# One program for attention and experts: the joints between its parts removed, row numbers kept as int32, and each batch's last addition and LayerNorm run between the routed blocks

### Which function is being tuned?

```python
x = L0_attn_x                                        # (8, 512, 128)
x = _layernorm(x + _L0_attn_ref(x, w_qkv, b_qkv, w_out, b_out), axis=-1)   # x1
# _L0_ffn_ref(x, ...), xf = x as (4096, 128)
gates = jax.nn.sigmoid(xf @ Wg)
vals, idx = jax.lax.top_k(gates, 2)
vals = vals / vals.sum(axis=-1, keepdims=True)
w = jnp.zeros((T, E), x.dtype).at[jnp.arange(T)[:, None], idx].add(vals)
shared = jax.nn.silu(xf @ Ws1) * (xf @ Ws3) @ Ws2
h = jax.nn.silu(jnp.einsum('td,edf->tef', xf, We1)) * jnp.einsum('td,edf->tef', xf, We3)
routed = jnp.einsum('tef,efd,te->td', h, We2, w)
out = (shared + routed) / 3
x = _layernorm(x + out, axis=-1)
```

### What does the change do?

The three blocks become one, in which each engine runs the attention's and then the experts' instructions. The number of a result row is kept as int32 in the row itself (`bitcast`), so the conversion before each indirect DMA goes. SyncE now loads block n+8 once the results of block n have been stored. The final part goes: in group k, SyncE loads the result rows of batch k - 2 after the group's last block and stores batch k - 3; VectorE adds batch k - 2 (both additions) ahead of its work on the group's block 6, and takes its statistics ahead of block 7; their mean and variance follow at the start of group k + 1, then GpSimd's four instructions, and ScalarE normalizes ahead of block 4. The groups 0 to 2 and 8 to 10 are written out, the others are a loop. The final additions no longer use TensorE. The rows for pairs (`yb`) and sums (`z`) have two buffers, of which the second is for the last batch alone.

```diff
@@ -475,10 +474,10 @@
             need(pool, scattered, CLEARED + 16 * NCH * TOP_K * b)
             for j in range(TOP_K):
                 pool.tensor_copy(rows[:, :, j, 0:D], x1[:]).then_inc(rows_done, 1)
-            need(pool, ids_done, b + 1)
-            pool.tensor_copy(rows[:, :, :, D], ids[:]).then_inc(rows_done, 1)
+            need(pool, ids_done, b)
+            pool.tensor_copy(rows[:, :, :, D].bitcast(I32), ids_i[:]).then_inc(rows_done, 1)
             need(pool, rows_done, 3 * (b + 1))
-            pool.tensor_scalar(ids[:], ids[:], float(NCH * P * TOP_K), None, ALU.add).then_inc(ids_done, 1)
+            pool.tensor_scalar(ids_i[:], ids_i[:], NCH * P * TOP_K, None, ALU.add).then_inc(ids_done, 1)

         def scatter_rows(pool, b, tiles):

...
@@ -691,11 +690,8 @@
             dve.tensor_tensor(ebT_low[:, b % 2, :], xT_bank, ebT_high[:, b % 2, :].bitcast(F32), ALU.subtract) \
                .then_inc(xT_low_done, 1)

-        part = ExitStack()
-        attention = part.enter_context(nc.Block())
-
...
@@ -1061,6 +1056,10 @@
         BESIDE = {0: ("counts", "valsT"), 1: ("oT",), 2: ("proj",), 7: ("x1T",), 8: ("gate",)}
         COUNT_AT, OWNER_AT = 16, 24
         STAGE_OF = {"counts": 1, "valsT": 1, "oT": 1, "proj": 2, "x1T": 3, "gate": 3}
+
+        yb = prob[:, 0].rearrange("p h c t -> p (h c t)")[:, TILES * D:TILES * D + 2 * 4 * TOP_K * D] \
+            .rearrange("p (b c j d) -> p b c j d", b=2, c=4, j=TOP_K)
+        y2_rows = y2_dram[1:1 + TOP_K * TILES * P, :].rearrange("(b p c j) d -> b p (c j d)", p=P, c=NCH, j=TOP_K)

         STEPS = 4 * B
         G = SLOTS // NBUF
...
@@ -1086,8 +1085,22 @@
         gT_copied = sem("gT_copied")
         y_ready = sem("y_ready")
         y_done = sem("y_done")
-        yrow_done = sem("yrow_done")
...
@@ -1095,11 +1108,16 @@
                 for r in range(NBUF):
                     block(k, r)

-            group(0)
-            with eng.Fori(1, G - 1) as k:
+            for k in range(3):
                 group(k)
-            group(G - 1)
-            group(G)
+            with eng.Fori(3, G - 1) as k:
+                group(k)
+            for k in range(G - 1, G + 2):
+                group(k)
+
+        def ends_batch(k, back):
+
+            return not isinstance(k, int) or 0 <= k - back < B

         def exists(k, r, back=0):
             return not isinstance(k, int) or 0 <= NBUF * k + r - back < SLOTS
@@ -1108,11 +1126,9 @@
         hT = scoreA[:].rearrange("p a b x -> p (a b) x")
         ys_bank = scoreB[:, 1]

-        part = ExitStack()
-        moe = part.enter_context(nc.Block())
-
-        @moe.gpsimd
-        def _(pool):
+
+        def moe_gpsimd(pool):
+            pool.wait_ge(pv_done, QUADS)
             pool.iota(block_no_i[:], pattern=[[0, 1]], base=0, channel_multiplier=1).then_inc(late_const, 1)
             pool.memset(turn[:], 1.0).then_inc(late_const, 1)
             pool.wait_ge(late_const, 2)
@@ -1123,24 +1139,33 @@
             copy_rows(pool, B - 1)
             scatter_rows(pool, B - 1, range(NCH))

+            def final_deviation(n):
+
+                need(pool, fmv_done, 4 * n + 4)
+                need(pool, norm_done, n)
+                pool.tensor_scalar(fve[:], fmv[:, :, 1], EPS, None, ALU.add).then_inc(fve_done, 1)
+                pool.tensor_scalar(fneg[:], fmv[:, :, 0], -1.0, None, ALU.mult).then_inc(fve_done, 1)
+                need(pool, fve_done, 2 * (n + 1))
+                pool.tensor_tensor(frs[:], fve[:], half[:], ALU.pow).then_inc(frs_done, 1)
+                need(pool, frs_done, n + 1)
+                pool.tensor_tensor(fmr[:], fneg[:], frs[:], ALU.mult).then_inc(fmr_done, 1)
+
             def block(k, r):
                 n = NBUF * k + r
+                if r == 0 and ends_batch(k, 3):
+                    final_deviation(k - 3)
                 if not exists(k, r):
                     return

                 need(pool, block_loaded[r], 16 * (k + 1))
-                need(pool, y_stored[r], 16 * k)
-                pool.tensor_copy(yrow_i[:, r:r + 1], eb[:, r, D:D + 1]).then_inc(yrow_done, 1)
-                need(pool, yrow_done, n + 1)
                 need(pool, y_done, n + 1)
-                pool.indirect_dma_start(y2_dram, bass.IndirectOffsetOnAxis(ap=yrow_i[:, r:r + 1], axis=0),
+                pool.indirect_dma_start(y2_dram, bass.IndirectOffsetOnAxis(ap=eb[:, r, D:D + 1].bitcast(I32), axis=0),
                                         yo[:, r, :], None, bounds_check=TOP_K * TILES * P, oob_is_err=False) \
                     .then_inc(y_stored[r], 16)

             run_blocks(pool, block)

-        @moe.sync
-        def _(sp):
+        def moe_sync(sp):

             store_x1(sp, B)
             sp.wait_ge(x1_stored, 64 * B)
@@ -1148,20 +1173,37 @@

             sp.wait_ge(scattered, CLEARED + 16 * TILES * TOP_K)

+            def load_pairs(n):
+
+                if not last(n):
+                    need(sp, pair_done, n)
+                sp.dma_start(yb[:, last(n)].rearrange("p c j d -> p (c j d)"),
+                             y2_rows[n] if isinstance(n, int) else y2_rows[bass.ds(n, 1)].rearrange("b p x -> (b p) x")) \
+                  .then_inc(yb_loaded[last(n)], 16)
+
+            def store_out(n):
+
+                need(sp, norm_done, n + 1)
+                sp.dma_start(out_rows[n] if isinstance(n, int) else out_rows[bass.ds(n, 1)].rearrange("b p x -> (b p) x"),
+                             z[:, last(n)].rearrange("p c d -> p (c d)")).then_inc(out_stored[last(n)], 16)
+
             def block(k, r):
                 n = NBUF * k + r
-                if not exists(k, r):
-                    return
-
-                need(sp, ebT_ready, n - NBUF + 1)
-                need(sp, y_done, n - NBUF + 1)
-                need(sp, yrow_done, n - NBUF + 1)
-                sp.dma_start(eb[:, r, :], slots_dram[bass.ds(n * P, P), :]).then_inc(block_loaded[r], 16)
+                if exists(k, r) or k == G:
+                    need(sp, y_stored[r], 16 * k)
+                if exists(k, r):
+                    sp.dma_start(eb[:, r, :], slots_dram[bass.ds(n * P, P), :]).then_inc(block_loaded[r], 16)
+
+                if r == NBUF - 1 and ends_batch(k, 2):
+                    load_pairs(k - 2)
+                if r == NBUF - 1 and ends_batch(k, 3):
+                    store_out(k - 3)

             run_blocks(sp, block)
-
-        @moe.vector
-        def _(dve):
+            sp.wait_ge(out_stored[0], 16 * (B - 1))
+            sp.wait_ge(out_stored[1], 16)
+
+        def moe_vector(dve):
...
@@ -1237,8 +1279,42 @@
             ebT_lows(0, 0)
             ebT_lows(1, 1)

+            def add_pair(n):
+
+                to = z[:, last(n)]
+                if last(n):
+                    dve.wait_ge(yb_loaded[1], 16)
+                else:
+                    need(dve, yb_loaded[0], 16 * (n + 1))
+                    need(dve, out_stored[0], 16 * n)
+                pairs = yb[:, last(n)]
+                dve.tensor_tensor(to, pairs[:, :, 0, :], pairs[:, :, 1, :], ALU.add).then_inc(pair_done, 1)
+                dve.wait_ge(pair_done, n + 1)
+                dve.tensor_tensor(to, to, xsum[:, n] if isinstance(n, int) else
+                                  xsum[:, bass.ds(n, 1)].rearrange("p b c d -> p (b c) d"), ALU.add).then_inc(z_done, 1)
+
+            def final_statistics(n):
+                dve.wait_ge(z_done, n + 1)
+                for c in range(4):
+                    dve.bn_stats(fst[:, c, :], z[:, last(n), c, :]).then_inc(fstats_done, 1)
+
+            def final_mean(n):
+                dve.wait_ge(fstats_done, 4 * n + 4)
+                need(dve, fmr_done, n)
+                dve.sem_inc(passed, 1)
+                for c in range(4):
+                    dve.bn_aggr(fmv[:, c, :], fst[:, c, :]).then_inc(fmv_done, 1)
+
+            dve.wait_ge(sum_done, B)
+
             def block(k, r):
                 n = NBUF * k + r
+                if r == 0 and ends_batch(k, 3):
+                    final_mean(k - 3)
+                if r == NBUF - 2 and ends_batch(k, 2):
+                    add_pair(k - 2)
+                if r == NBUF - 1 and ends_batch(k, 2):
+                    final_statistics(k - 2)
                 if exists(k, r):
                     dve.wait_ge(silu_done, n + 1)
                     need(dve, gT_ready, n - 1)
@@ -1253,8 +1329,7 @@

             run_blocks(dve, block)

-        @moe.scalar
-        def _(act):
+        def moe_scalar(act):
             for n in range(STEPS):
                 b, c = n // 4, n % 4
                 if c % 2 == 0:
@@ -1276,8 +1351,17 @@
             ebT_highs(0, 0)
             ebT_highs(1, 1)

+            def final_normalize(n):
+                need(act, fmr_done, n + 1)
+                for c in range(4):
+                    at = z[:, last(n), c, :]
+                    ins = act.activation(at, at, ACT.Identity, scale=frs[:, c:c + 1], bias=fmr[:, c:c + 1])
+                ins.then_inc(norm_done, 1)
+
```

(105 more changed lines are left out.)

### What does the profiler show before the change?

How to read it: one execution, slowest core, us unless ns; L and a number is a source line. 1 busy time by engine, 2 the same in 40 slices (tenths; PEclk the granted TensorE clock), 3 DMA queues, 4 the chain that set the end, 5 groups by cost and what they waited for, 6 DMA issues and landing times. The chain is left out here.

```text
span 752.8 us, 17081 instructions
## 1 busy us (share of the span) xinstructions
PE 671.8 (89%) x4621; PEld 322.5 (43%) x4622; DVE 542.0 (72%) x1201; ACT 433.5 (58%) x973; POOL 286.4 (38%) x491
## 2 busy tenths in 40 slices
PE   2899999999999999999999999889989888888334
PEld 1232334334343333333333332328877666666211
DVE  4967777889979979979979989756856444545125
ACT  1066677676767667767667776744325444544106
POOL 2133132223434333343352352242435555555506
PEclk9999999999999999999999999999999999999758
DMA  4357776543342342343243241050122222222044
GB/s 79 78 131 153 151 146 114 107 96 68 74 106 53 66 112 60 55 113 70 48 102 90 46 88 55 3 152 22 40 58 66 63 62 62 63 63 58 13 168 168
DMA packets 161848, 62.57 MB, mean 83 GB/s; under 512 B 110586, under 2 KB 155516, under 8 KB 161808
## 3 DMA queue, kind: packets, MB, share of 16 engines
q1 hardware_dynamic: 154112, 48.55, 29.2%
q0 software_dynamic: 5648, 13.26, 6.0%
q10 hardware_dynamic: 2048, 0.27, 0.3%
HBM read 38.04 MB, written 24.26 MB: 83 GB/s over the span
## 5 line engine op out<-in xcount | busy, mean ns | idle before, releaser
L923 DVE TENSOR_REDUCE mx<-scoreA 128x2 f32<-128x1024 f32 x256 | 305.7, 1220 | 66.7 <-PE scoreA L980 64.2
L889 ACT ACTIVATE prob<-scoreB 128x512 f32<-128x512 f32 x512 | 279.3, 600 | 115.9 <-PE scoreB L994 111.4
L980 PE MATMUL scoreA<-ks,qs 72*128 72x512 bf16 x512 | 205.2, 408 | 12.2 <-DMA ks<-parts_dram 9.6
L994 PE MATMUL scoreB<-qs,ks 74*128 74x512 bf16 x512 | 200.3, 394 | 6.3 <-ACT prob L889 3.0
L1014 PE MATMUL pvp<-prob,v 128*32 128x512 f32 x1024 | 138.1, 612 | 0.8 <-ACT pv_sb L881 0.8
L980 PEld LDWEIGHTS scoreA<-ks,qs 72*128 72x128 bf16 x512 | 50.9, 102 | 152.8 <-DVE mx L923 73.6
L1136 POOL DMA_INDIRECT y_dram<-prob x72 | 70.2, 975 | 72.8 <-ACT prob L1290 58.2
L814 POOL CAST parts<-qk 128x256 bf16<-128x256 f32 x32 | 12.6, 395 | 214.0 <-ACT v_raw L563 195.2
L994 PEld LDWEIGHTS scoreB<-qs,ks 74*128 74x128 bf16 x512 | 49.7, 98 | 101.9 <-ACT prob L889 79.7
L488 POOL DMA_INDIRECT slots_dram<-rows,slot_i x64 | 63.3, 989 | 27.2 <-issue 17.7
L1245 DVE TENSOR_TENSOR prob<-scoreA,prob 128x256 f32<-128x256 f32 x72 | 30.6, 425 | 46.3 <-ACT prob L1284 46.3
(11 more groups left out here) (177 smaller groups left out, 911.4 us busy)
## 6 DMA issues: line engine op xcount, KB each, us to landing
qs<-parts_dram SPq DMA_DIRECT2D x96, 96.0 KB
parts_dram<-parts SPq DMA_DIRECT2D x32, 192.0 KB, 3.7
slots_dram<-blank POOLq DMA_DIRECT2D x9, 520.0 KB
prob<-slots_dram SPq DMA_DIRECT2D x72, 65.0 KB, 1.8
ks<-parts_dram SPq DMA_DIRECT2D x64, 64.0 KB
prob<-y_dram SPq DMA_DIRECT2D x8, 512.0 KB, 4.4
ks<-parts_dram SPq DMA_DIRECT2D x32, 96.0 KB
xin<-in_L_attn_x SPq DMA_DIRECT2D x32, 64.0 KB, 2.1
```

The lines of the kernel that those rows point to most:

```text
L889: act.activation(prob[:, i % 2, j, 2 * u + c, :], scoreB[:, c], ACT.Exp, scale=SCALE).then_inc(exp_done, 1)
L923: dve.tensor_reduce(mx[:, i % 2, at // 2, at % 2 * 2:at % 2 * 2 + 2], scoreA[:, at % 2], AX.X, ALU.max).then_inc(max_done, 1)
L980: ins = pe.matmul(scoreA[:, at % 2, c], qs[0:KR, st, j, qc * P:(qc + 1) * P], ks[0:KR, st, j, :], start=True, stop=True)
L994: pe.matmul(scoreB[:, c], ks[0:KM, i, j, kc * P:(kc + 1) * P], qs[0:KM, i, j, :], start=True, stop=True).then_inc(b_ready, 1)
```

### What were the times without the change?

| | before |
|---|---|
| median of 3 runs | 753.06 us (752.21 to 755.68) |
| span of the profiled execution | 752.8 us |
| PE busy | 671.8 us (89%), 4621 instructions |
| DVE busy | 542.0 us (72%), 1201 |
| ACT busy | 433.5 us (58%), 973 |
| POOL busy | 286.4 us (38%), 491 |
| mean granted TensorE clock | 0.973 |
| DMA | 62.57 MB, mean 83 GB/s |

### What happened to the run time?

The edit saved 4.9% of the run time.

The changed kernel takes 718.26 us (median of 4 runs, 716.92 to 719.39) against 753.02 us of the kernel before on the same chip: a ratio of 0.9513, 95% interval 0.9478 to 0.9549. That is 35 us less.

A forecast was written before the change was run, and what follows sets the result against it. The prediction took the routed blocks and what follows them to decide. With the blocks even, 31 us off after the last turn and 1.5 at the joint after attention, 753 - 31 - 1.5 = 720.5 us, range 708 to 733.

The forecast's parts named there:

- the tail: From TensorE's last block turn to the kernel's end: 24 us with only the last batch left, 31 us less.
- what the cast costs a block: Routed blocks: without GpSimd's cast TensorE saves some 0.2 us for each of 72 blocks, 14 us less.
- what the interleaved work costs: Routed blocks: added VectorE and ScalarE work costs 1.5 to 2 us for each of 7 groups, 12 us in all.
- an even result: Routed blocks: cast saving and added work roughly cancel, from 8 us better to 14 us worse.
- the start: Ahead of the routed blocks: removing the joint after attention gives 1 to 2 us, entered as 1.5 in the sum.
- The cause that the prediction gave first place: After the last turn: only the last batch is left to sum and normalize, 31 us less.
- the joint after attention: Between attention and the experts' part: making the blocks one gives 1 to 2 us.
- The fear of the loads: Routed blocks: a batch's 4 to 5 us load of result rows may delay the block loads behind it.

### Why was the forecast right, and which of its steps were not?

**The main cause.** Casting 128 row numbers on GpSimd ahead of each scatter set the pace of the 72 routed blocks. With that cast removed and nothing else changed but the wait that let a block's buffer be loaded again, the kernel went to 0.9507 (0.9490 to 0.9523) of its time, the same as the whole change (0.9513). With a copy of the same size put back into the changed kernel the ratio was 0.9926 (751.28 against 756.14 us); at most 9 of the 33 us that the copy cost went with a lower granted clock of TensorE. The cast itself was 0.20 us; the price was the late start of the scatter behind it, 0.95 us after the cast's end in the groups of the loop. With the scatter's 0.97 us GpSimd needed 2.12 us a block, 17.0 us for eight, and that is what a group of eight blocks took in the whole ring (load, turn, matmuls, scaling, scatter), since a block's load waits for the cast eight blocks before. Each scatter started about 7 us after its result was ready. Without the cast it starts 0.8 to 0.9 us after its result, eight blocks take 12.7 us, and TensorE is busy for 92.5 of 93 us.

**Right: the forecast of 720.5 us, range 708 to 733.** Measured were 718.26. That it lies so near is in part luck: two of its terms were off by 15 and 7.5 us, and two more by 3, and they offset each other in part, as the next paragraphs show.

**Right but for 3 us: the tail.** The prediction counted 24 us from the last turn (TensorE's turning of a block, its first step there) to the end, 31 less than before. The trace has 26.4 against 54.6 us, 28.1 less. It counted 6 us from the last turn to the last scatter and there are 8.6. From there to the load it counted 4 us and there are 2.2; the load took 3.2 us instead of 5. The additions, statistics, GpSimd's and ScalarE's work took about what it said. For the store it counted 2.5 us, as in the kernel before; from the end of the last normalization to the end there are 5.8, because the DRAIN of GpSimd, of 7.5 us, now ends last.

**Wrong in size: what the cast costs a block.** The prediction read TensorE's idle time before a turn, 0.2 to 0.4 us, and put down 0.2 us a block, 14 us. The kernel with int32 row numbers alone went from 140.9 to 111.9 us for its turns, 0.41 us for each interval, 29 us. In steady groups it was 17.0 us for eight blocks before and 12.7 after, 0.55 us a block. The idle time directly before the turn is only one of the waits: with GpSimd late, the other waits of the ring lengthen too. In 110 us of the kernel before (580 to 690 us) VectorE waited 36.5 us for silu and 18.8 us for the high half, ScalarE 30.7 us for h; in 105 us of the kernel with int32 alone (575 to 680 us) these were 25.5, 2.6 and 20.0 us. Of the 14.6 us between last turn and last scatter another 7 went with the cast.

**Wrong in size: what the interleaved work costs.** The prediction put down 12 us. With the sums at the end the turns took 111.9 us, and 113.2 in the program of one block; with the sums between the blocks they took 131.4 us: 18 to 19.5 us. The gain was 15 us too small and the loss 7.5 us too small in the prediction, and the 2 us between its 14 and its 12 it rounded to nothing. Together that leaves the routed blocks 9.5 us shorter where an even result was forecast, 1.5 us outside its bounds for this stage, 8 us better to 14 us worse. The total came out close because against these 9.5 us the tail and the start fell short by 3 and 3.5 us.

**The cause that the prediction gave first place is not the one that pays.** It gave the tail 31 of its 32.5 us. Moving the sums between the blocks does shorten what follows the last turn, from 47.4 us (int32 alone) to 26.4, 21 us. Of these, 5.3 us come with the single block, which has 42.1 us with all sums at the end. So the interleaving itself takes 15.7 us off the tail and puts 18.2 us on the blocks. With int32 row numbers and no joints, but all sums at the end, the kernel had a ratio of 0.9451 (0.9429 to 0.9472), below the full change; the two were timed on different chips, and their intervals are 0.0006 apart.

**Wrong: the joint after attention.** The prediction gave it 1 to 2 us. No gain shows there: the first turn starts at 557.3 us with the joints and at 558.6 us without them, all else equal. The joint ahead of the final part was inside the prediction's tail. Without it the first load of the sums starts 2.2 us after the last scatter's start, with it 8.7, but the kernel takes only 3.4 us less. The joint's time is the DRAIN of GpSimd, 8.5 us long; in one block a DRAIN of 7.5 us comes at the end of the program and takes back 3.3 us there. The turns of the changed kernel begin 2.1 us later than before; six kernels, all with the same attention part in one program, begin them between 556.2 and 560.0 us, so this is read as variation from run to run, with one trace for each; that it is no effect of the change is not shown.

**The fear of the loads was unfounded.** The 512 KB load of a batch was said to delay the block loads behind it. Without seven of these loads the turns took 131.0 us instead of 131.4.

**Why the 18 to 19.5 us are lost is settled in part.** In each steady group two of eight intervals carry most of it, 3.57 and 2.47 us where int32 alone has 1.56 and 1.51. The first is ScalarE's: it waits 0.9 us for GpSimd and normalizes for 1.65 us ahead of a silu. Behind two of these gaps, in which TensorE stood for about 2 us, its granted clock was 0.50 for some 4 us; that is 3.4 us of its work at most. With GpSimd's and ScalarE's work left out this interval is 1.59 us, but the next two grow to 3.59 and 2.96, as VectorE then waits for the batch before to be stored (11.6 us in five waits). With VectorE's work left out, but not its waits, the turns still took 128.9 us. No one of these waits is the cause alone, and how the loss divides between them stays open. Whether a different placement would remove them was not tried.

**What the scatter's busy time means.** By the Trainium skill, "Perfetto Trace Analysis", section "DMA Instruction — SWDGE (GPSIMD)", the profiled time of such an instruction ends when its descriptors are made, not when the data has moved. The trace agrees: the scatter is busy for 0.98 us, and its data lands a median of 2.3 us after issue. The Trainium skill, "DMA: Bandwidth & Descriptors", section "Anatomy of one DMA — SWDGE (gpsimd) path", gives 2.0 us plus the bytes over 436,000 as the time of one; for 64 KB that is an estimate of 2.15 us, against 2.1 us as the shortest and 2.3 us as the median in the trace.

### What carries over to other kernels?

When an engine that looks half idle runs behind at the end of a pipelined stage (here five scatters after the last matmul), its period sets the pace: add up instruction, wait and instruction over one pass of its loop (0.20 + 0.95 + 0.97 us), not its busy time, and compare with the period of the stage (here 17.0 us for eight blocks, the same). Take the waits from the middle of the stage: in its last group, outside the loop, the same wait was 0.78 us. Once that limit is gone, work put between the blocks is no longer free: time it against the same work at the end, with the other improvements in both. Test a change of several parts one part at a time, because a right total can hide that one part gave everything and another gave nothing. After a joint is taken out, look at the end of the program too, as its wait may only have moved there.

### What did the runs show of the hardware that was not expected?

A tiny instruction ahead of an indirect DMA on GpSimd that reads its result costs far more than its busy time. A scatter right behind a scatter starts 0.30 us after it. Behind a cast of 0.20 us it starts 0.78 us after the cast's end where the code is written out and 0.95 us after it in the loop; behind an int32 copy of 0.19 us it is 0.79 and 0.97 us.

The DRAIN with which GpSimd ends a block took 7.5 to 9.0 us when it came after the scatters of the routed blocks, even when the last of them had been issued 10 us before (full change), and 0.3 us at the end of a block without scatters. It took 6.4 us at the joint after attention, where it cost the kernel nothing that shows.

In the kernel with int32 row numbers alone the steady period of the blocks was 1.58 us (12.7 us for eight), though the blocks then wait for the store of the results eight blocks earlier.

In the changed kernel TensorE stood for about 2 us in the long gap of each steady group. Behind two of these gaps its granted clock was 0.50 (1.2 GHz) for some 4 us, behind two others with much the same idle time it stayed at 1.00. An engine kept waiting can so cost more than the wait itself.
